# Two-layer graph attention: loads of queries and sums issued by ScalarE, and another order of work at a layer's end

## What was changed

- The loads of query windows and of sums are issued by ScalarE. The first target of each group comes from a small table on partition 0, seven values a pass, used for the query windows and for the writes of sums. SyncE keeps the row fetches and the zero fills.
- The last group of a layer holds three tiles of edges and five of padding; the change computes three, and ScalarE widens its one-hot before the exponential.
- In the step behind the last group, TensorE turns and projects the attention of the last item beside the hidden layer of the item before it, VectorE does the first norm of the last item ahead of the second norm of the item before it (whose sum is kept in `prod`), and the stores and the next layer's projections of the older item move one step later.
- Three scratch tiles of a fallback branch now lie in `onehot_f`.

```diff
@@ SyncE
-            def load_pass(l, t, j, first_round=False, last_round=False, fetch=True):
-                i = ROUND * t + j
-                _, firsts = nc.values_load_multi_w_load_instructions(
-                    base_all[0:1, bass.ds(RING * i, RING)], engines=[mybir.EngineType.SP], ...
-                def load_window(s):
-                    sp.wait_ge(query_spread, done(l * GROUPS + 4 * i + s - 2))
-                    sp.dma_start(q_win[:, s % 2, :], q_table[l][bass.ds(firsts[s], WIN), :]).then_inc(q_win_loaded[s % 2], 16)
...
-                for s in range(RING):
-                    if not (start and s < 2):
-                        load_window(s)
-                    if s == 0 and not (first_round and j < LAG):
-                        load_nsum(l, i - LAG, l * GROUPS + 4 * i - 2)
-                    if fetch:
-                        fetch_rows(l, t, j, s, first_round, last_round)
+            def fetch_pass(l, t, j, first_round=False, last_round=False):
+                for s in range(RING):
+                    fetch_rows(l, t, j, s, first_round, last_round)
@@ TensorE
                         if not edges and first:
-                            sum_group(RING - 1, (l + 1) * GROUPS - 1)
+                            sum_group(RING - 1, (l + 1) * GROUPS - 1, LAST_TILES)
+                            turn_h1(b, PAIR)
+                            pe.wait_ge(h1_t_ready, done(b))
+                            turn_attn(m, w)
+                            project_hidden(l, b, PAIR)
+                            project_attn(l, m, m - 2, w)
+                            project_ffn(l, b, PAIR)
+                            return
...
+                            if not edges and not first and s == 1 and l + 1 < L:
+                                turn_h2(b - 1, PAIR)
+                                project_kvq(l, b - 1, b, PAIR)
@@ ScalarE
+            def load_firsts(i):
+                _, firsts = nc.values_load_multi_w_load_instructions(
+                    firsts_all[0:1, bass.ds(i * FIRSTS, FIRSTS - 1)], engines=[mybir.EngineType.Activation], ...
+                return firsts
+
-            def write_sums(l, g, s, n, first_write=False):
+            def write_sums(l, first, s, n, first_write=False):
                 act.wait_ge(group_summed, done(n))
                 nc.scalar.copy(carry[:, s % 2, :], acc).then_inc(carry_ready, 1)
-                _, (first,) = nc.values_load_multi_w_load_instructions(
-                    base_all[0:1, bass.ds(g, 1)], engines=[mybir.EngineType.Activation], ...
...
+            def load_window(l, first, s, n):
+                act.wait_ge(query_spread, done(n - 2))
+                act.dma_start(q_win[:, s % 2, :], q_table[l][bass.ds(first, WIN), :]).then_inc(q_win_loaded[s % 2], 16)
+
+            def load_nsum(l, j, written, w=PAIR):
+                act.wait_ge(sums_written, 16 * (written + 1))
+                act.wait_ge(attn_ready, done(l * ITEMS + j - 1))
+                act.dma_start(nsum[:, 0:w], window_rows(sums[l], j * PAIR, w)).then_inc(nsum_loaded, 16)
...
                         i = ROUND * t + j
+                        if edges or first:
+                            firsts = load_firsts(i)
...
                         if not edges and first:
-                            write_sums(l, GROUPS - 1, RING - 1, (l + 1) * GROUPS - 1)
+                            write_sums(l, firsts[0], RING - 1, (l + 1) * GROUPS - 1)
+                            load_nsum(l, LAST, (l + 1) * GROUPS, QUAD)
+                            store_item(l, i - LAG - 2, b - 1, PAIR)
+                            copy_h1_t(b, PAIR)
+                            copy_attn_t(m, w)
+                            relu_hidden(l, b, PAIR)
+                            return
...
                             if edges:
-                                copy_onehot_t(s + 1, n + 1)
-                                if fetch:
+                                copy_onehot_t(s + 1, n + 1, following)
+                                if not (last and s >= 2):
+                                    load_window(l, firsts[s + 3], s, n + 2)
+                                if first and s == 0:
+                                    load_nsum(l, i - LAG, l * GROUPS + 4 * i - 2)
+                                if not last:
                                     fetch_rows(l, t, RING * j + s)
-                                exp_scores(s, n)
+                                if ending:
+                                    if l + 1 < L:
+                                        copy_h2_t(b, wb)
+                                    widen_onehot(s, n, here)
+                                exp_scores(s, n, here)
@@ VectorE
                         if not edges:
                             if first:
                                 divide_sums(m, w)
-                            if second:
+                                first_norm(l, i - LAG, m, w, range(5 + RSQRT_STEPS))
+                                second_norm(l, i - LAG - 1, b, wb, range(1), kept)
+                                first_norm(l, i - LAG, m, w, range(5 + RSQRT_STEPS, NORM_STEPS))
+                                second_norm(l, i - LAG - 1, b, wb, range(1, NORM_STEPS), kept)
+                            else:
                                 second_norm(l, i - LAG - 1, b, wb, range(NORM_STEPS))
-                            if first:
-                                first_norm(l, i - LAG, m, w, range(NORM_STEPS))
                             return
```

More of the change, by code:

```diff
@@ L218, in gnn @@
         g_dup = sb("g_dup", [P, 4])
-        g_bc = sb("g_bc", [P, P])
-        g_same = sb("g_same", [P, P])
-        g_tmp = sb("g_tmp", [P, P])
+        flat_onehot_f = onehot_f[:].rearrange("p s t c -> p (s t c)")
+        g_bc, g_same, g_tmp = (flat_onehot_f[:, k * P:(k + 1) * P] for k in range(3))
         g_msg = sb("g_msg", [P, SW])
@@ L660, in project_kvq, with turn_onehot, project_edges @@
                 last.then_inc(kvq_projected, 1)
-            def turn_onehot(s, n):
+            def turn_onehot(s, n, tiles=TILES):
                 pe.wait_ge(onehot_built, done(n))
                 pe.wait_ge(onehot_t_ready, done(n - 1))
-                for t in range(TILES):
+                for t in range(tiles):
                     last = pe.transpose(t_bank[:, t, :], onehot[:, s % RING, t, :], ident_b[:])
                 last.then_inc(onehot_turned, 1)
-            def project_edges(l, i, s, n):
+            def project_edges(l, i, s, n, tiles=TILES):
                 pe.wait_ge(attr_loaded[s], 16 * (l * ITERS + i + 1))
                 pe.wait_ge(key_used, done(n - 1))
-                for t in range(TILES // 2):
+                for t in range(min(tiles, TILES // 2)):
                     last = pe.matmul(e_bank[:, t::TILES // 2, :], attr[:, s, t * P:(t + 1) * P], we_sb[:, l, :],
@@ L681, in spread_query, with sum_group @@
                 pe.wait_ge(query_used, done(n - 1))
-                for t in range(TILES):
+                for t in range(tiles):
                     last = pe.matmul(q_bank[:, t, :], onehot_t[:, s % 2, t, :], q_win[:, s % 2, :], start=True, stop=True)
                 last.then_inc(query_spread, 1)
-            def sum_group(s, n):
+            def sum_group(s, n, tiles=TILES):
                 pe.wait_ge(carry_onehot_built, done(n))
@@ L691, in sum_group @@
                 pe.wait_ge(msg_ready, done(n))
-                for t in range(TILES):
+                for t in range(tiles):
                     last = pe.matmul(acc, onehot_f[:, s % 2, t, :], msg[:, s % 2, t, :],
-                                     start=False, stop=(t == TILES - 1))
+                                     start=False, stop=(t == tiles - 1))
                 last.then_inc(group_summed, 1)
@@ L772, in one_pass @@
                             if edges:
-                                spread_query(l, i, s, n)
-                                turn_onehot(s + 1, n + 1)
+                                here, following = (LAST_TILES if last_pass and k == RING - 1 else TILES for k in (s, s + 1))
+                                spread_query(l, i, s, n, here)
+                                turn_onehot(s + 1, n + 1, following)
                                 if not (last_pass and s == RING - 1):
-                                    project_edges(l, i + (s + 1) // RING, (s + 1) % RING, n + 1)
+                                    project_edges(l, i + (s + 1) // RING, (s + 1) % RING, n + 1, following)
                             if second and s == 0:
@@ L782, in one_pass @@
                                 turn_attn(m, w)
-                            if second and s == 3 and l + 1 < L:
+                            if not edges and not first and s == 1 and l + 1 < L:
+                                turn_h2(b - 1, PAIR)
+                                project_kvq(l, b - 1, b, PAIR)
+                            if second and (edges or not first) and s == 3 and l + 1 < L:
```

(96 more changed lines are left out.)

106 lines of the change are left out of this document (52 added, 54 removed).

## What the kernel has to compute

```python
h = jnp.maximum(_layernorm(x, axis=-1), 0.0)
for l in range(2):
    Qh, Kh, Vh = (h @ w[l] for w in (wq, wk, wv))         # as (n, 4, 16)
    Eh = edge_attr @ we[l]
    s = jnp.sum(Kh[src] * Qh[dst] * Eh, axis=-1, keepdims=True) / np.sqrt(DH)
    score = jnp.exp(jnp.clip(s, -5.0, 5.0))
    msg = Vh[src] * score
    wV = jax.ops.segment_sum(msg, dst, num_segments=n)
    Z = jax.ops.segment_sum(score, dst, num_segments=n)
    h_attn = (wV / (Z + 1e-06)).reshape(n, D)
    h1 = layer_norm(h + (h_attn @ wo + bo), g1, be1)
    ffn = jax.nn.relu(h1 @ w1 + b1) @ w2 + b2
    h = layer_norm(h1 + ffn, g2, be2)
return x + h
```

## Baseline

| | |
|---|---|
| median of 3 runs | 4025.0 us (4019.87 to 4026.68) |
| profiled execution, its time and its span | 4025.55 us, 4023.7 us |
| TensorE matmul, busy | 3066.2 us (76%), granted clock 0.715 |
| VectorE busy | 2471.6 us (61%) |
| GpSimd busy | 2901.3 us (72%) |
| ScalarE busy | 1005.1 us (25%) |
| loads of rows by SyncE / of query windows / of sums | 8192 / 392 / 94 issues |

### Profiler output for the unedited kernel

The page is one execution under the profiler, slowest core; times in us unless marked ns, Lnnn a source line. Parts: engine busy times, 40 slices in busy tenths (PEclk is TensorE's granted clock), DMA queues, the critical chain, the costliest instruction groups (busy, mean ns, idle before and its releaser), DMA issues.

```text
span 4023.7 us, 96402 instructions
## 1 busy us (share of the span) xinstructions
PE 3066.2 (76%) x21566; PEld 2929.8 (73%) x21566; DVE 2471.6 (61%) x8703; ACT 1005.1 (25%) x2034; POOL 2901.3 (72%) x3060
## 2 busy tenths in 40 slices
PE   6777777777788877777867787787878777787886
PEld 5776776777777767767857676777768777777775
DVE  5466666656566666666744666666665656666666
ACT  4222222222222222222312222222222222222222
POOL 2777777777777777777747777777777777777773
PEclk8777777777777677777756767667676777767677
DMA  7334333333333333333323333333333333333332
GB/s 217 88 91 123 93 86 95 89 91 89 92 91 91 89 95 88 92 93 93 96 53 87 89 90 89 87 91 86 89 91 85 91 85 91 88 88 87 91 88 63
DMA packets 341925, 371.54 MB, mean 92 GB/s; under 512 B 198273, under 2 KB 240386, under 8 KB 341346
## 3 DMA queue, kind: packets, MB, share of 16 engines
q0 software_dynamic: 97472, 199.82, 18.9%
q10 hardware_dynamic: 132288, 126.30, 11.4%
q1 hardware_dynamic: 111714, 41.55, 4.1%
HBM read 329.27 MB, written 38.07 MB: 91 GB/s over the span
## 4 chain that ended last, share of the span: by engine, by line
SPq 73%; issue 18%; PE 4%; DVE 3%; DMA 1%; ACT 0%; ACTq 0%; DVEq 0%
SPq L419 51%; SPq L409 16%; SPq L463 4%; SPq L458 1%; PE q_bank L683 1%; SPq L482 1%; PE e_bank L674 1%; PE acc_bank L693 1%; DMA q_win<-q_table 0%; PE t_bank L667 0%; SPq L462 0%; DMA sums<-carry 0%; PE e_bank L712 0%; PE hid_bank L635 0%; DMA q_table<-msg 0%
## 5 line engine op out<-in xcount | busy, mean ns | idle before, releaser
L559 POOL DMA_INDIRECT kv<-kv_table,src_slot x3046 | 2896.9, 951 | 1060.1 <-issue 1051.7
L683 PE MATMUL q_bank<-q_win,onehot_t 80*128 80x64 f32 x6272 | 1108.8, 351 | 650.0 <-issue 382.6
L683 PEld LDWEIGHTS q_bank<-q_win,onehot_t 80*128 80x128 f32 x6272 | 1052.7, 262 | 722.2 <-issue 621.4
L674 PE MATMUL e_bank<-we_sb,attr 128*128 128x128 f32 x3136 | 710.4, 399 | 139.9 <-DVE prod L1316 125.4
L674 PEld LDWEIGHTS e_bank<-we_sb,attr 128*128 128x128 f32 x3136 | 635.2, 299 | 154.7 <-issue 153.7
L874 ACT CAST onehot_t<-t_bank 80x1024 f32<-80x1024 bf16 x393 | 396.2, 1008 | 1368.7 <-PE t_bank L667 1311.5
L693 PE MATMUL acc_bank<-msg,onehot_f 128*80 128x68 f32 x6272 | 659.8, 273 | 0.8 <-ACT onehot_f L885 0.8
L1328 DVE TENSOR_TENSOR prod<-prod,q_bank 128x512 f32<-128x512 f32 x392 | 269.5, 687 | 628.6 <-PE q_bank L683 624.1
L693 PEld LDWEIGHTS acc_bank<-msg,onehot_f 128*80 128x80 f32 x6272 | 635.5, 191 | 1.0 <-ACT onehot_f L885 1.0
L1351 DVE TENSOR_TENSOR msg<-kv,msg 128x192 f32<-128x192 f32 (+2 forms) x1176 | 319.7, 327 | 261.8 <-ACT msg L879 261.2
L1316 DVE TENSOR_TENSOR prod<-kv,e_bank 128x512 f32<-128x512 f32 (+1 forms) x392 | 262.7, 670 | 295.0 <-DMA kv<-kv_table,src_slot 232.5
(11 more groups left out here) (133 smaller groups left out, 2148.4 us busy)
## 6 DMA issues: line engine op xcount, KB each, us to landing
sp_kv<-kv_table SPq DMA_DIRECT2D x8192, 0.5 KB
attr<-in_edge_attr_t ACTq DMA_DIRECT2D x396, 256.0 KB
kv<-kv_table,src_slot POOLq DMA_INDIRECT x3046
act_kv<-kv_table ACTq DMA_DIRECT2D x2048, 0.5 KB
sums<-carry ACTq DMA_DIRECT2D x392, 21.2 KB
q_win<-q_table SPq DMA_DIRECT2D x392, 20.0 KB
sums<-zeros SPq DMA_DIRECT2D x8, 850.0 KB, 6.9
nsum<-sums SPq DMA_DIRECT2D x94, 68.0 KB
```

The source lines that it names most:

```text
L559: nc.gpsimd.indirect_dma_start(out=kv[:, s, t, :], out_offset=None, in_=kv_table[l][:, :], in_offset=bass.IndirectOffsetOnAxis(ap=src_slot ...
L674: last = pe.matmul(e_bank[:, t::TILES // 2, :], attr[:, s, t * P:(t + 1) * P], we_sb[:, l, :], start=True, stop=True)
L683: last = pe.matmul(q_bank[:, t, :], onehot_t[:, s % 2, t, :], q_win[:, s % 2, :], start=True, stop=True)
```

## A guess before measuring

GpSimd's gathers were taken as the floor in the second layer, with SyncE some 2% above it in the first. Savings of 34, 15 and 5 us made 54; with a little kept back for ScalarE's delays, 3972 us, range 3950 to 4005.

## On the chip

New time over old: 0.9892, so faster.

The changed kernel takes 3981.85 us (median of 4 runs, 3978.01 to 3983.67) beside 4025.84 us of the kernel before: 0.9892 of it, 95% interval 0.9875 to 0.9909. The profiled execution took 3978.01 us and spans 3976.1 us.

What follows compares the result with a forecast made beforehand.

Steps and rivals of the forecast that it cites:

- main step: Gathers of the first layer: with loads off SyncE, GpSimd keeps 1.253 us a gather throughout, saving 34 us.
- the slower outcome of 4085 us: ScalarE: queued query loads delay the exponentials, a group takes about 0.15 us more; 4085 us, chance of slower 0.05.
- The layer's end: Steps at each layer's end: norm and three-tile group save 7 to 8 us a layer, 15 us in all.
- The norm: Layer's end: attention of the last item first hides the older item's 5.6 us second norm in the wait for TensorE.
- The three-tile group: Last group of a layer: computing three tiles shortens the steps ahead of the norm by an estimated 2 us.
- The 5 us from consumers that end closer: Second layer: consumers end closer behind the last gather, for an estimated 5 us more.
- the first term: Gather stretch of the first layer: 0.022 us for each of half of the 3046 gathers, 34 us.

## Afterwards

### Why the prediction was right in its main step and wrong in its parts

The prediction was 3972 us, within 3950 to 4005, and the changed kernel took 3981.85 (0.9892 of before, 0.9875 to 0.9909).

**The main cause, shown.** In the first layer SyncE's queue was full and held GpSimd back: in 1300 us of it the trace shows no wait of SyncE, while GpSimd made 392 gathers in 500 us. The change takes the query windows, their first targets and the loads of sums off that queue, and GpSimd then gathers without a pause, 399 in 500 us, 1.253 us each. With the moved loads alone the kernel took 3989.9 us beside 4021.6, and its gathers 1910.5 us in the first layer instead of 1939.0. A SyncE that kept all these loads but left out 12 of the 128 rows of each tile it fetches gave the same: 3989.3 us and 1909.9. The first of these runs still makes every transfer, and the second leaves every query load where it was, so most of the gain (ratios of 0.9917 and 0.9915 by themselves, 0.9892 for the whole change) comes from issue time on one queue, and neither from ScalarE, nor from an earlier query, nor from fewer transfers. The Trainium skill, "DMA: Bandwidth & Descriptors", section "Issuing engines are not separate DMA queues", says that starting DMAs on several engines only saves the sequencer's time to start them, usually a small thing beside the transfer. This trace agrees with the first half; here the saved time was most of the gain, since one queue started 8192 row fetches and 486 other loads.

**The size of that step: right in the sum, by luck.** Predicted were 34 us, half of 3046 gathers at 0.022 us each, all in the first layer, as GpSimd was taken to be the limit in the second. Measured were 29.4 us in the first and 4.6 in the second. The rate of 392 gathers was read from 500 us in the middle of the first layer and did not hold for all of it. By GpSimd's timeline of the kernel before, 19 of its gathers came after an idle time of more than 0.45 us (25 us in all beyond the usual 0.30), the first at 343.91 and the last at 1708.31 us, and none in the 297 us from there to the layer's last gather. Nor was SyncE faster in the second layer. It issues one load of sums a pass of four groups, so these issues show its pace over six passes in the middle of the first layer and over six in the second (start us, us, what):

```profile
1007.15 0.41 SPq L482 DMA_DIRECT2D nsum<-sums  x1
...
1246.40 0.40 SPq L482 DMA_DIRECT2D nsum<-sums  x1
...
2535.80 0.41 SPq L482 DMA_DIRECT2D nsum<-sums  x1
...
2776.09 0.41 SPq L482 DMA_DIRECT2D nsum<-sums  x1
```

A pass of SyncE took 39.9 and 40.0 us here, and 38.4 in six passes at the end of the first layer (1724.98 to 1955.13); the 31.2 gathers that GpSimd makes in a pass take 39.1 us at 1.253 each. So SyncE was the slower queue in the second layer too, and showed no wait there from 2500 to 3800 us; but GpSimd stood for it only from 3508.54 us on, three times, 3.2 us beyond the usual 0.30. That the ring of row buffers covered the lag until then, and why the passes at a layer's end are faster, was not tried.

**ScalarE** takes 486 more issues without setting the pace, as forecast: with them it is below 1% of the chain that ended last, and the slower outcome of 4085 us, from exponentials that come late, did not appear.

**The layer's end: 20 us forecast, 12.2 measured, and split otherwise.** The forecast was 15 us for the two layer ends, 5.6 us a layer from taking the second norm of the item before the last off the path and 2 us from computing three tiles of the last group and not eight, and 5 more in the second layer from consumers that end closer behind the last gather. GpSimd's pause between the layers and the tail behind its last gather shortened by 5.4 and 6.8 us, 12.2 in all.

- The norm was mis-sized. Its 5.6 us stood on the chain of waits, but the last item's attention was being turned, copied and projected on TensorE and ScalarE meanwhile. VectorE's and TensorE's timelines of the kernel before, from the division of the last sums to the first norm:

```profile
2024.12 0.18 DVE L1238 TENSOR_SCALAR zrec<-nsum 128x16 f32<-128x16 f32 x1 [3.27 <-DMA nsum<-sums]
...
2024.96 0.28 DVE L1270 TENSOR_TENSOR res<-hid_bank,h_b 128x128 f32<-128x128 f32 x1
...
2026.98 1.94 PE L622 MATMUL no_bank<-wo_sb,attn_t 65*128 65x64 f32 x8 [0.76 <-ACT attn_t L840]
...
2030.37 0.42 DVE L1251 TENSOR_TENSOR res<-no_bank,h_all 128x256 f32<-128x256 f32 x1
```

  and VectorE's of the kernel after:

```profile
1988.97 0.17 DVE L1271 TENSOR_SCALAR zrec<-nsum 128x16 f32<-128x16 f32 x1 [1.23 <-DMA nsum<-sums]
...
1994.11 0.42 DVE L1284 TENSOR_TENSOR res<-no_bank,h_all 128x256 f32<-128x256 f32 x1 [4.22 <-PE no_bank L601]
```

  Before, the projection ended at 2028.92 (2026.98 and 1.94), so the norm held the last item back for 1.45 us and not for 5.6. After, VectorE stands idle for 4.22 us at the same place. From division to first norm the time went from 6.25 to 5.14 us in the first layer and from 6.51 to 5.14 in the second: 1.1 and 1.4 us a layer.
- The three-tile group was mis-sized the other way. With the last group computed as eight tiles again the changed kernel's pause was 4.0 us longer and its tail 2.7, where 2 and 2 had been forecast.
- The 5 us from consumers that end closer were too many. With the moved loads alone, the division of the last sums in the second layer came 18.0 us behind the last gather instead of 19.9, and with the rows left out 16.8: 1.9 and 3.1 us.

**The parts do not add.** The sum treated the layer's end as a term of its own. With the new end alone, loads left on SyncE, the kernel took 4022.8 us beside 4021.6: no gain (1.0003, 0.9993 to 1.0012). While SyncE's queue is full, the consumers trail the gathers and the last groups are worked off behind the last gather; the twelve steps of the older item's second norm, which the new order puts in one piece between the messages of one of these groups and the keys of the next, then lie on the path. From these messages to these keys passed 4.4 us, and 2.0 with the norm spread over two groups as before; TensorE stood idle for 3.27 us and not 0.39, and its next 22 matmuls took 3.96 us at a granted clock of 0.50 and not 2.22 at 1.00. With the norm spread as before, the same kernel took 4014.3 us beside 4022.0. The steps are not all of that: in the first layer the division came 5.4 us sooner behind the last gather, of which they are 2.4, and 2.1 were there ahead of them, whose cause the runs leave open. What the pause and the clock cost each was not tried apart.

With the loads on SyncE, the new end and some of SyncE's rows left out, the kernel took 3980.7 us: as fast as the whole change. There VectorE waited for gathered rows even behind the twelve steps (0.72 us), so they did not hold up the keys. TensorE's pause and its lower clock are in the changed kernel too: it stood idle for 3.06 us at the same place, and its sixteen matmuls behind that took 2.34 us. Whether spreading the norm as before would make the changed kernel faster was not tried.

**Where the missing us are.** By the profile's spans the gain is 47.6 us against a sum of 54: about 9 less for the norms (2.5 instead of 11.2), about 3 more for the short groups (6.7 instead of 4), 3.0, what is left of the 12.2, instead of 5 for the consumers, and 1.4 ahead of the first gather, which the sum did not have and no run explains. The medians put the gain at 44.0 us. That the total came within 10 us owes something to luck: the second layer made up in the first term what the first lacked, and the short groups part of what the norms lacked.

### What to carry to other kernels

Where one queue never waits and the engine beside it stands idle for longer than its usual gap, the queue's issue time is the price of a group, and anything taken off it counts until the next limit. The count of operations in equal windows (392 and 399 here) told that limit within 0.1%; how long the loss lasts has to be read over the whole layer. A piece of work on the chain of waits is worth only what it delays the operation that follows, so look for what another engine finishes in the same stretch before giving it its full length. Work placed into a gap is free only while that gap exists: try such an order together with the part that makes the gap.

### What the runs showed of the hardware

GpSimd's indirect DMAs of 128 rows came 1.25 us apart in all the runs in which it was the limit, with a record of 0.94 us and 0.30 us of nothing behind it. The Trainium skill, "Perfetto Trace Analysis", section "GPSIMD Engine Instruction", advises to time GpSimd by the spacing from start to start and not by the recorded span. The trace agrees: GpSimd's busy share of the changed kernel, 73%, hides that it was full.

A pause of TensorE near a layer's end cost more than its length. Behind 3.27 us of idle time sixteen matmuls took 2.34 us at a granted clock of 0.50; behind 0.39 us the same sixteen took 1.31 us at 1.00. In the changed kernel they took 2.34 us behind 3.06 us of idle time, at 0.50.
